# A streamed matrix product with row sums: other tail pieces, one VectorE loop, and a row sum that comes with the parts

**Profiler page.** The page is one execution under the profiler, slowest core; times in us unless marked ns, Lnnn a source line. Parts: engine busy times, 40 slices in busy tenths (PEclk is TensorE's granted clock), DMA queues, the critical chain, the costliest instruction groups (busy, mean ns, idle before and its releaser), DMA issues.

```text
span 144.1 us, 2875 instructions
## 1 busy us (share of the span) xinstructions
PE 105.7 (73%) x785; PEld 99.3 (69%) x785; DVE 97.2 (67%) x242; ACT 96.5 (67%) x71; POOL 4.8 (3%) x15
## 2 busy tenths in 40 slices
PE   0400899959596795959597695959689998889990
PEld 0400998858495785848596684849587987789970
DVE  0304569586574849578474859668479898999993
ACT  3204569596684849577584859668486986699891
POOL 1000000000000000000000000000000000000083
PEclk9999999999999999999999999999999999999997
DMA  7899999999989898989898989898999999999923
GB/s 230 369 392 468 422 438 453 407 468 392 476 384 476 384 484 376 491 369 491 369 491 369 491 369 491 369 491 369 419 435 425 425 425 430 422 403 404 394 76 116
DMA packets 4853, 58.16 MB, mean 404 GB/s; under 512 B 542, under 2 KB 1182, under 8 KB 2674
## 3 DMA queue, kind: packets, MB, share of 16 engines
q1 hardware_dynamic: 4706, 57.93, 95.2%
q10 hardware_dynamic: 144, 0.20, 0.4%
HBM read 57.60 MB, written 0.52 MB: 403 GB/s over the span
## 4 chain that ended last, share of the span: by engine, by line
DMA 73%; PE 10%; DVE 6%; issue 3%; ACT 3%; DVEq 1%; SPq 1%; POOLq 0%; POOL 0%; ACTq 0%
DMA xw<-loop 73%; PE acc L419 10%; ACT x_ring L261 3%; DVE dve_out L311 2%; DVE parts L304 1%; DVE y_sum L370 1%; DVE row_sum L364 1%; DVE parts L306 1%; SPq L201 1%; POOL y L189 0%; POOLq L81 0%; DVE row_sum L367 0%; DVEq L304 0%; SPq L194 0%; DVEq L346 0%
## 5 line engine op out<-in xcount | busy, mean ns | idle before, releaser
L419 PE MATMUL acc<-parts,x_ring 128*128 128x258 f32 (+1 forms) x744 | 100.1, 291 | 34.7 <-ACT x_ring L261 27.4
L419 PEld LDWEIGHTS acc<-parts,x_ring 128*128 128x128 f32 (+1 forms) x744 | 94.2, 194 | 40.4 <-issue 31.6
L261 ACT ACTIVATE x_ring<-xw 128x2048 fp32r x36 | 67.7, 1910 | 36.2 <-POOLq L184 26.6
L311 DVE SCALAR_TENSOR_TENSOR dve_out<-xw 128x1024 bf16 x46 | 56.1, 1220 | 0.0
L304 DVE CAST parts<-xw 128x256 fp32r (+1 forms) x56 | 15.1, 269 | 35.1 <-POOLq L184 26.3
L306 DVE TENSOR_TENSOR parts<-xw,parts 128x256 fp32r<-128x256 f32 (+1 forms) x56 | 21.2, 378 | 4.7 <-DVE parts L304 0.3
L270 ACT ACTIVATE x_ring<-xw 128x1024 fp32r x20 | 19.5, 1047 | 4.6 <-POOLq L184 4.6
L189 POOL TENSOR_SCALAR y<-y_sum,row_sum 128x128 f32<-128x128 f32 x7 | 4.4, 642 | 136.3 <-DVE row_sum L367 136.3
L284 ACT ACTIVATE x_last<-x_final 128x640 fp32r<-128x640 f32 (+2 forms) x9 | 5.5, 673 | 0.5 <-DMA x_final<-ends 0.4
L419 PE MATMUL acc<-parts_last,x_last 128*128 128x258 f32 x40 | 5.5, 291 | 0.0
L419 PEld LDWEIGHTS acc<-parts_last,x_last 128*128 128x128 f32 x40 | 5.0, 189 | 0.4 <-ACT x_last L284 0.2
(11 more groups left out here) (17 smaller groups left out, 3.6 us busy)
## 6 DMA issues: line engine op xcount, KB each, us to landing
xw<-loop SPq DMA_DIRECT2D x12, 3456.0 KB, 26.1
xw<-loop SPq DMA_DIRECT2D x2, 1728.0 KB, 27.2
xw<-loop SPq DMA_DIRECT2D x1, 2880.0 KB, 25.7
xw<-loop SPq DMA_DIRECT2D x1, 2304.0 KB, 25.5
xw<-loop SPq DMA_DIRECT2D x3, 576.0 KB, 26.8
x_final<-ends SPq DMA_DIRECT2D x5, 320.0 KB, 22.9
xw<-loop SPq DMA_DIRECT2D x1, 1152.0 KB, 26.7
x_final<-ends SPq DMA_DIRECT2D x1, 640.0 KB, 27.9
```

The source lines that it names most:

```text
L261: nc.scalar.activation(x_ring[:, slot(s):slot(s) + UNIT, :], xw[:, bass.ds(at, UNIT), 0:B], ACT.Copy).then_inc(x_ready, UNIT)
L311: return nc.vector.scalar_tensor_tensor(tiles(dve_out[0:rows, buf, 0:n * f // 2], n), low(words[:, :, 0:f // 2]), 0.0, low(words[:, :, f / ...
L419: return nc.tensor.matmul(acc[:, b, 0:N], x, parts, start=first, stop=last)
```

**Starting point.**

- time, median of 3 runs: 146.11 us
- profiled execution, its own time: 145.95 us
- its span in the trace: 144.1 us
- TensorE busy: 105.7 us (73%)
- VectorE busy: 97.2 us (67%)
- ScalarE busy: 96.5 us (67%)
- GpSimd busy: 4.8 us (3%)
- read from memory: 57.60 MB, 403 GB/s over the span
- chain that ended last: transfers 73%, TensorE 10%, VectorE 6%, ScalarE 3%

**Computes.**

```python
# r_entity_idxs: (1024, 12500) float32 of 0.0 and 1.0; W: (128, 12500) float32
entities = jnp.einsum('be,le->bl', entity_idxs, W)
s = jnp.sum(entity_idxs, axis=1)
s_safe = jnp.where(s != 0, s, 1.0)
scale = jnp.where(s != 0, 1.0 / s_safe, 1.0)
return entities * scale[:, None]
```

**Modification.**

- The tail of 20 ring tiles comes as pieces of 6, 4, 4, 2, 2, 1, 1 tiles in place of 5, 4, 3, 3, 2, 1, 1, 1. ScalarE copies all units of two tiles whole but the last one, where before all ten units of the tail were copied tile by tile.
- VectorE works on the ring in one loop of 23 rounds, always two tiles at a time. The W of the last tiles is loaded at the start and split ahead of the loop.
- The ones stand behind the first part, and a zero behind the second, so that adding the parts also gives the row sum in column 128. The banks are finished in six groups; for the first three GpSimd makes the row sum safe; ScalarE scales the banks of the fourth and fifth group, VectorE checks one more of the last blocks in ScalarE's place.
- The general path's loads are issued by ScalarE and no longer by SyncE.

```diff
-SUM = 2
-TAIL = (5, 4, 3, 3, 2, 1, 1, 1)
+TAIL = (6, 4, 4, 2, 2, 1, 1)
-W_LAST_BEHIND = MAIN // PIECE - 1
-DVE_CHECKS = 5
+DVE_CHECKS = 6
+POOL_DONE = 3
+POOL_BANKS = DONE[POOL_DONE - 1][1]
...
-    N = SUM + 2 * L
+    PART = L + 1
+    N = 2 * PART
...
# GpSimd
-            for d, (b0, b1) in enumerate(DONE[:-1]):
-                pool.wait_ge(inverse_done, d + 1)
+            for d, (b0, b1) in enumerate(DONE[:POOL_DONE]):
                 pool.wait_ge(y_summed, d + 1)
                 for b in range(b0, b1):
-                    nc.gpsimd.tensor_scalar(y[:, b, :], y_sum[:, b, :], row_sum[:, b, 1:2], None,
+                    words = y_sum[:, b, L:L + 1]
+                    nc.gpsimd.tensor_scalar(row_sum[:, b, 0:1], words, 0.0, words, ALU.is_equal,
+                                            ALU.add).then_inc(pool_sums, 1)
+                pool.wait_ge(inverse_done, d + 1)
+                for b in range(b0, b1):
+                    nc.gpsimd.tensor_scalar(y[:, b, :], y_sum[:, b, 0:L], row_sum[:, b, 1:2], None,
                                             ALU.mult).then_inc(y_ready, 1)
# SyncE
             sp.dma_start(xw_short[0:short, 0, :], edge(0)).then_inc(short_in, 16)
+            sp.dma_start(w_last[:, :, :], tiles(edge(1), LAST)).then_inc(w_last_in, 16)
...
-                if k == W_LAST_BEHIND:
-                    sp.dma_start(w_last[:, :, :], tiles(edge(1), LAST)).then_inc(w_last_in, 16)
...
# ScalarE
-            with act.Fori(0, MAIN // RING) as r:
-                with act.Fori(0, RING // DEEP) as i:
-                    for s in range(SLOTS):
-                        unit(RING * r, i, s)
-            with act.Fori(0, sum(TAIL) // DEEP) as i:
+            with act.Fori(0, UNITS // SLOTS - 1) as i:
                 for s in range(SLOTS):
-                    unit_singly(MAIN, i, s)
+                    unit(i, s)
+            unit(UNITS // SLOTS - 1, 0)
+            unit_singly(UNITS // SLOTS - 1, 1)
...
+            def scale(d):
+                act.wait_ge(inverse_done, d + 1)
+                act.wait_ge(y_summed, d + 1)
+                for b in range(*DONE[d]):
+                    nc.scalar.activation(y[:, b, :], y_sum[:, b, 0:L], ACT.Copy,
+                                         scale=row_sum[:, b, 1:2]).then_inc(y_act_ready, 1)
+
             check(6)
-            check(5)
+            scale(3)
+            scale(4)
             b0, b1 = STORES[-1]
-            act.wait_ge(y_ready, b1)
+            act.wait_ge(y_ready, DONE[POOL_DONE - 1][1])
+            act.wait_ge(y_act_ready, 2)
             act.dma_start(out_pairs[:, b0:b1, :], y[:, b0:b1, :]).then_inc(y_out, 16)
# VectorE
             dve.wait_ge(w_last_in, 16)
-            split(w_last[:, :, :], parts_last[:, :, :], MAIN // UNIT + 2).then_inc(parts_last_ready, 1)
-            with dve.Fori(0, sum(TAIL) // DEEP) as i:
+            split(w_last[:, :, :], parts_last[:, :, :], 2).then_inc(parts_last_ready, 1)
+
+            with dve.Fori(0, UNITS // SLOTS) as i:
                 for s in range(SLOTS):
-                    unit_singly(MAIN, i, s)
+                    u = SLOTS * i + s
+                    at = DEEP * i % RING + slot(s)
+                    dve.wait_ge(tiles_in, UNIT * u + UNIT)
+                    dve.wait_ge(products_done, used(u - SLOTS))
+                    split(xw[:, bass.ds(at, UNIT), B:ROW], parts[:, slot(s):slot(s) + UNIT, :],
+                          u + 3).then_inc(parts_ready, UNIT)
+                    dve.wait_ge(dve_checked, used(u - 2))
+                    low_sum(xw[:, bass.ds(at, UNIT), 0:B], u + 1, s).then_inc(dve_checked, 1)
...
                 return nc.vector.tensor_reduce(y_sum[:, b0:b1, :],
-                                               acc[:, b0:b1, SUM:N].rearrange("p b (k l) -> p b l k", k=2),
+                                               acc[:, b0:b1, 0:N].rearrange("p b (k l) -> p b l k", k=2),
                                                AX.X, ALU.add)
...
+            def add(pair):
+                dve.wait_ge(bank_full, pair + 1)
+                add_parts(*DONE[pair]).then_inc(y_summed, 1)
+
+            def inverse(pair):
+                dve.wait_ge(pool_sums, DONE[pair][1])
+                inverse_row_sum(*DONE[pair]).then_inc(inverse_done, 1)
...
             check(2)
-            finish(0)
+            add(0)
             check(3)
-            finish(1)
+            add(1)
+            inverse(0)
             check(4)
-            finish(2)
+            inverse(1)
+            add(2)
+            check(5)
+            inverse(2)
             finish(3)
```

More of the change, by code:

```diff
@@ L97, in rec_kernel @@
         dve_out = sb("dve_out", [P, 2, UNIT * B // 2], BF16)
-        act_out = sb("act_out", [P, 2, LAST * P], BF16)
+        act_out = sb("act_out", [P, 1, LAST * P], BF16)
         one = sb("one", [P, 1], BF16)
@@ L101, in rec_kernel @@
         row_sum = sb("row_sum", [P, BANKS, 2], F32)
-        y_sum = sb("y_sum", [P, BANKS, L], F32)
+        y_sum = sb("y_sum", [P, BANKS, L + 1], F32)
         y = sb("y", [P, BANKS, L], F32)
@@ L137, in rec_kernel @@
         y_summed = sem("y_summed")
+        pool_sums = sem("pool_sums")
         y_ready = sem("y_ready")
+        y_act_ready = sem("y_act_ready")
         y_last_ready = sem("y_last_ready")
@@ L176, in _ @@
         def _(pool):
-            nc.gpsimd.memset(parts[:, :, 0:SUM].bitcast(F32), 1.0)
-            nc.gpsimd.memset(parts_last[:, :, 0:SUM].bitcast(F32), 1.0)
+            nc.gpsimd.memset(parts[:, :, L:PART].bitcast(F32), 1.0)
+            nc.gpsimd.memset(parts[:, :, N - 1:N].bitcast(F32), 0.0)
+            nc.gpsimd.memset(parts_last[:, :, L:PART].bitcast(F32), 1.0)
+            nc.gpsimd.memset(parts_last[:, :, N - 1:N].bitcast(F32), 0.0)
             nc.gpsimd.memset(one[:, :], 1.0)
@@ L212, in _ @@
             sp.dma_start(out_pairs[:, BANKS - 1:BANKS, :], y[:, BANKS - 1:BANKS, :]).then_inc(y_out, 16)
[L214 to L247, removed]
+            sp.wait_ge(y_out, 16 * (1 + len(STORES)))
         @block.scalar
@@ L253, in _, with unit, unit_singly @@
                                  ACT.Copy).then_inc(x_ready, 1)
-            def unit(base, i, s):
-                u = base // UNIT + SLOTS * i + s
+            def unit(i, s):
+                u = SLOTS * i + s
                 act.wait_ge(tiles_in, UNIT * u + UNIT)
                 act.wait_ge(products_done, used(u - SLOTS))
-                at = DEEP * i + slot(s)
-                nc.scalar.activation(x_ring[:, slot(s):slot(s) + UNIT, :], xw[:, bass.ds(at, UNIT), 0:B],
+                nc.scalar.activation(x_ring[:, slot(s):slot(s) + UNIT, :],
+                                     xw[:, bass.ds(DEEP * i % RING + slot(s), UNIT), 0:B],
                                      ACT.Copy).then_inc(x_ready, UNIT)
-            def unit_singly(base, i, s):
-                u = base // UNIT + SLOTS * i + s
+            def unit_singly(i, s):
+                u = SLOTS * i + s
                 act.wait_ge(products_done, used(u - SLOTS))
@@ L268, in unit_singly @@
                     act.wait_ge(tiles_in, UNIT * u + j + 1)
-                    at = DEEP * i + slot(s) + j
-                    nc.scalar.activation(x_ring[:, slot(s) + j:slot(s) + j + 1, :], xw[:, bass.ds(at, 1), 0:B],
+                    at = (UNIT * u + j) % RING
+                    nc.scalar.activation(x_ring[:, slot(s) + j:slot(s) + j + 1, :], xw[:, at:at + 1, 0:B],
                                          ACT.Copy).then_inc(x_ready, 1)
-            with act.Fori(0, MAIN // RING) as r:
-                with act.Fori(0, RING // DEEP) as i:
-                    for s in range(SLOTS):
-                        unit(RING * r, i, s)
-            with act.Fori(0, sum(TAIL) // DEEP) as i:
+            with act.Fori(0, UNITS // SLOTS - 1) as i:
                 for s in range(SLOTS):
-                    unit_singly(MAIN, i, s)
+                    unit(i, s)
+            unit(UNITS // SLOTS - 1, 0)
+            unit_singly(UNITS // SLOTS - 1, 1)
             for k, (b0, b1, j0, j1) in enumerate(FINAL):
@@ L292, in check, with load_w, load_x @@
                                      ACT.Copy, accum_out=low_max[:, 1 + UNITS + c:2 + UNITS + c]).then_inc(act_checked, 1)
+            def scale(d):
[4 more added lines that the diff above has]
+                                         scale=row_sum[:, b, 1:2]).then_inc(y_act_ready, 1)
             check(6)
-            check(5)
+            scale(3)
+            scale(4)
             b0, b1 = STORES[-1]
-            act.wait_ge(y_ready, b1)
+            act.wait_ge(y_ready, DONE[POOL_DONE - 1][1])
+            act.wait_ge(y_act_ready, 2)
             act.dma_start(out_pairs[:, b0:b1, :], y[:, b0:b1, :]).then_inc(y_out, 16)
+            act.wait_ge(path_known, 1)
+            with act.If(act.value_load(inexact[0:1, 0:1], min_val=0, max_val=MOST) != 0):
+                def load_w(first, n, source, rows=P):
```

(43 more changed lines are left out.)

**Effect.** Change in run time: +2.7%.

| | before | after |
|---|---|---|
| time, median | 146.13 us (145.76 to 146.23, 6 runs) | 149.97 us (149.33 to 150.68, 6 runs) |
| ratio to before, 95% interval | 1 | 1.0267 (1.0231 to 1.0304) |
| profiled execution, its own time | 145.95 us | 150.68 us |
| its span | 144.1 us | 148.9 us |
| TensorE's last product of the last tiles ends | 140.19 us | 142.29 us |

The change makes the kernel 3.84 us slower. The profiled execution is the longest of the six of the changed kernel, 0.7 us above their median, so the traces differ by more than the medians do: 4.73 us in time, 4.95 us in the issue of the last store. The two last lines of the table split that: 2.10 us of it has come by TensorE's end, and 2.85 us comes behind it.

A forecast was written before the change was run, and what follows sets the result against it. Tiles from memory bound the kernel up to about 125 us, then TensorE. TensorE's end 1.7 us later, against a finish of 1.1 for 1.5 us, gave +1.3, less unevenness +1.1: 147.2 us, between 146.0 and 148.0.

The forecast's parts named there:

- TensorE's end: End of TensorE's work on the tiles: forecast at about 141.9 us, 1.7 us later than the 140.2 us before.
- a step that the prediction had with the wrong sign: Row sums and VectorE's finish: sums act beside the chain; last store 1.1 us after TensorE's end, before 1.5 us.
- the queue of work on VectorE behind the banks: After TensorE's end: this queue goes, so the last store is issued 1.1 us after that end, before 1.5 us.
- the expected gain of 0.4 us: From TensorE's end to the last store: 1.1 us taken where the kernel before had 1.5 us.
- the small gain which the prediction took for pieces that land unevenly: Landing of the pieces: a little off the span, taking its change from +1.3 to +1.1 us.
- The pair's 2.07 us from landing to TensorE: First copy of the piece of four, a pair: 2.05 us from landing to TensorE, which starts at about 125.9 us.
- the 0.3 us after each four tiles: In the tail: copying in pairs leaves TensorE waiting 0.3 us after each four tiles, once or twice.
- the prediction's 1.7 us for this step: Tail pieces and pair copies: TensorE starts 0.6 us earlier with two tiles more, plus waits, and ends 1.7 us later.
- The last weights ahead of the stream: Start of the stream: no cost counted; the opposite case had them help the stream run 1% faster.
- the general path's new place: The general path's loads, issued by ScalarE: said to act beside the chain of tile transfers, with no size given.
- The strongest way to the other side: Stream 1% faster, tiles landing 1.3 us earlier at the end, shorter finish: 145.6 us; chance of faster 0.13.

**Why the prediction missed the size.**

The prediction was 147.2 us, 146.0 to 148.0, slower; the kernel took 149.97, for 146.13 before. The direction held and the size did not.

**The main cause is a step that the prediction had with the wrong sign.** It said that the change to the row sums acts beside the chain that ends last, and that the queue of work on VectorE behind the banks goes. It counted 1.1 us from TensorE's end to the last store where the kernel before had 1.53, a gain of 0.4 us. In the trace of the changed kernel it is 4.38 us. The change gives GpSimd the safe row sum of the first three groups of banks, so VectorE's reciprocal waits for GpSimd, and GpSimd's queue has the scaling of the group before in front of that sum: two scalings of 1.39 us together. VectorE stood idle 1.71 and 0.84 us, and all later banks stood behind it. With everything that the change does behind the ring of tiles (call it the new finish) put alone into the kernel before, the kernel took 148.40 us for 146.08; with those five sums back on VectorE and nothing else different, 146.20. Alone, the round trip by GpSimd is thus worth 2.20 us, against 3.84 for the whole change. Taken out of the changed kernel it gave 1.50 us by the medians (149.97 to 148.47), of few executions that lie 1.4 to 1.7 us apart. Turning GpSimd's order round in the changed kernel (next sum first, then the scaling) cut the first wait to 0.44 us, and the time from 149.97 to 148.96. The profile of the kernel before held the warning: GpSimd took 642 ns for one scaling, and its scaling of the banks ran until 141.69 us, just ahead of the last store.

The traces give the round trip the same size with and without the other changes. From VectorE's start on the first full banks to the last store:

| what was changed in the kernel before | VectorE starts on the first full banks | last store is issued | between |
|---|---|---|---|
| nothing | 136.16 us | 141.72 us | 5.56 us |
| the last weights loaded first | 136.31 | 141.88 | 5.57 |
| the tail's pieces and copies | 138.47 | 144.04 | 5.57 |
| the new finish, all sums on VectorE | 136.34 | 142.00 | 5.66 |
| the new finish | 136.33 | 144.35 | 8.02 |
| everything, but all sums on VectorE | 138.67 | 144.31 | 5.64 |
| everything, GpSimd's order turned | 138.56 | 145.16 | 6.60 |
| everything | 138.68 | 146.67 | 7.99 |

The round trip is 2.36 us in one pair (8.02 less 5.66) and 2.35 in the other (7.99 less 5.64), and the turned order takes away 1.39 of it.

**What that move could have saved was never large.** VectorE's own safe row sum takes 0.21 us. Moved, it became about 0.3 us on GpSimd, plus a queue. Even with all sums on VectorE, the new finish left the last store 1.64 us after TensorE's end, against 1.53 before: no queue had gone, as VectorE had also been given a sixth check, of 0.5 us. So even the expected gain of 0.4 us was not there to be had. The Trainium skill, in GPSIMD Engine Reference, 4.1 Engine selection, sends elementwise work to VectorE and not to GpSimd, and puts operations of one input on GpSimd near line rate. The traces agree on the first: a 128x1 sum took 333 ns on GpSimd and 212 ns on VectorE. They show that the price of one operation is not what decides here; where it stands in the queue is.

**TensorE's end came out near the forecast by luck.** It was forecast at 141.9 us, after the second piece of four tiles, landing at 123.8, and a whole pair's copy; it came at 142.29. That piece's pair was copied from 124.79 on, 1.0 us later than forecast, so that the small gain which the prediction took for pieces that land unevenly had the wrong sign too. From the pair's first product, at 126.86, TensorE needed 15.4 us to its end where 16.0 had been forecast. The pair's 2.07 us from landing to TensorE appeared as predicted; the 0.3 us after each four tiles appeared up to 124.64, but not behind the pair, where the forecast had counted it. With only the tail's pieces and copies changed the kernel took 146.97 us, 0.9 more than before. The trace of one of its longer executions, of 148.16 us, shows TensorE 1.8 us later, with that piece 0.9 us later than forecast; without that lateness it would be 0.9 us, which is an estimate from these two figures and fits the median. So the prediction's 1.7 us for this step is about twice what the tail's new pieces cost by themselves.

**The finish does not hang on TensorE's end.** The prediction went on from there. In the traces VectorE works from the first full banks to the last store with hardly a gap where it does not wait for GpSimd, and these banks were full 2.52 us later than before in the changed kernel, TensorE's end only 2.10: its last forty products took 5.03 us for 5.50. That adds 0.4 us.

**The last weights ahead of the stream cost the tail nothing**, as taken: with that alone, 146.10 us for 146.08. Neither did the general path's new place show. The strongest way to the other side, a faster stream whose tiles land 1.3 us earlier at the end, did not come: the piece of four landed later than forecast.

**What stays open.** By the medians the new finish alone (+2.32 us) and the tail alone (+0.89) leave 0.63 us of the 3.84. Between the traced executions they leave 0.11 us: 2.41 (148.36 less 145.95) and 2.21 (148.16 less 145.95) of 4.73. The two counts differ because executions lie apart: the tail alone took 146.72 to 146.97 us three times and 148.16 to 148.30 twice, and its median is of the shorter group and its trace of the longer. Of the 27 executions of the kernel before beside the experiments 26 lie between 145.76 and 146.47 us. The kernels whose executions lie apart are also those whose stream starts later. With the transfers as before, the first piece is used at 12.74 to 12.94 us in three traces. With the last weights first it was used at 13.88, of which 0.76 us is their 320 KB at the 431 GB/s of the stream (an estimate from the windows of before); with the tail's new pieces at 14.34, though nothing more stands ahead of it; with both at 15.21 to 15.35, in three traces. The executions of each of these kernels lie 1.3 to 1.7 us apart. A later stream may thus hold the 0.63 us, but that is argued, not shown: what delays it was not isolated, no short execution of the kernel with the tail alone was traced, and new pieces and early weights were not tried together without the new finish. VectorE's one loop and the early split of the last weights were not run alone either.

**What to carry to other kernels.**

When a step of a chain is moved to another engine, cost it as: the way there, what stands in that engine's queue at that moment, the operation, the way back; here a step of 0.2 us, taken from VectorE five times, cost the kernel before 2.2 us when nothing else was changed ahead of it. An engine that takes work in order should be given what others wait for ahead of what ends with itself: the sum of the next group before the scaling of this one. At the end of a kernel, read the last microseconds of each engine as one schedule; a lower sum of busy time (VectorE had 3 us less) says nothing about it.

**What the hardware showed that was not expected.**

The start of the stream is not the same for all kernels that move the same bytes. The first piece of 3456 KB is used at 15.35 us in place of 12.74; ScalarE's first copy of it, before and after:

```profile
12.74 3.72 ACT L261 ACTIVATE x_ring<-xw 128x2048 fp32r x2 [7.36 <-POOLq L184]
...
15.35 3.72 ACT L235 ACTIVATE x_ring<-xw 128x2048 fp32r x2 [9.23 <-POOLq L190]
```

The 320 KB more ahead of it explain 0.76 us by the estimate above. A slower stream explains little of the rest: in windows of the trace of before, 442 GB/s move in each microsecond from 6 to 13 us, and after the change 359 to 442; but with GpSimd's order turned it was 415 to 442, and the piece was used at 15.21 all the same. What differs is how much had moved by then. Up to that first copy it is 4.42 MB before (347 GB/s over 12.74 us) and 5.45 MB after (355 over 15.35), and 5.49 MB with the order turned (361 over 15.21). Less the 0.33 MB of the last weights that is 0.7 MB more, some 1.6 us at 431 GB/s, by an estimate from these figures. So bytes of later pieces had been moved while the first was not yet complete. From there on both kernels take 8.2 us for a piece: the twelfth is used at 103.04 before and 105.58 after, still 2.5 us later. In the tail most of that is made up, partly since the last weights no longer come ahead of it: the piece of four was copied 1.0 us later than forecast.

The Trainium skill, in DMA: Bandwidth & Descriptors, "Why a DMA increments its semaphore by 16 and not by 1", says that a transfer runs on up to 16 engines that finish independently, and that only the full count means that all has landed. By it, a piece is complete only with the last of its engines, while the others may be moving bytes of the next. That would agree with the 0.7 MB moved ahead of its completion, but no row here shows the engines one by one.
